# Graph layer on one Trainium2 core: weight matrix moved behind the aggregation, node features loaded a second time by column blocks

## Chip, cores and metric

One core of one Trainium2 chip. The metric is the device time of one execution in microseconds (us). The kernel before has a median of 228.22 us over 3 runs (225.65 to 228.54). The profiled execution took 227.54 us, of which 225.8 us are the span that the profile shows.

## What is computed

```python
h = relu(layernorm(x))            # x: 4096 x 64
support = h @ weight              # weight: 64 x 64
mask = (adj != 0)                 # adj: 4096 x 4096, float32, about 4 ones in a row
rank = cumsum(mask, axis=1); deg = rank[:, -1:]
k = minimum(deg, 100); pos = rank - (deg - k)
w = mask * where(pos > 0, 0.5 ** (k - pos), 0.0)
out = x + w @ support + bias
```

Each row of w holds powers of one half: 1 for the row's last neighbour, 1/2 for the one before it, and so on.

## The kernel before

**Tiling.** The 4096 rows of adj make four supers of 1024 rows, two for each of two streams (stream 0: supers 0 and 2, stream 1: supers 1 and 3). The columns make 32 blocks of 127 and a rest of 32, walked from the right edge to the left, since the weight of a neighbour depends on how many follow it. So a stream has 66 steps, 33 for each super. Stream 1 runs DELAY = 2 ticks behind stream 0. A program-wide list ENTRIES holds the 132 pairs of tick and stream; I number them entry 0 to 131. Entries 2k-2 and 2k-1 are tick k of stream 0 and of stream 1.

**One entry.** TensorE transposes eight 128x128 tiles of adj (upper halves of the float32 words, read as bf16) into tr_ps (`transpose`). VectorE turns them into a 0/1 mask (`mask`). TensorE multiplies the mask by a triangular matrix (`count`, two halves of 512 rows, g = 0 and 1), so that the PSUM tile cnt_ps holds exponents. ScalarE takes exp (`encode`, two halves) and writes the weights wts. VectorE reads the running count back from row 0 of wts and puts it in row 0 of the next block's mask (`carry`); the next count of this stream waits for it. TensorE then multiplies the weights by the block of sp, the 64 columns of support in a high and a low part (128 columns), and adds into acc_ps (`products`). Masks and transposes are made ahead (`following`, table NEAR), products behind (tables LAGS, FROM, FLUSH, DEFER, in MADE).

**Support.** x is loaded in row tiles (x_sb), one super at a time, and each is a set. VectorE sums and centres it into xc, ScalarE squares, VectorE sums squares, GpSimd takes the power -1/2 and scales (`scale`), TensorE transposes (`transpose_x`), ScalarE rectifies into h_t (`rectify`), VectorE copies the 32 columns shared by neighbouring sets (`overlap`), TensorE multiplies by the weight matrix (`multiply`, 65 matmuls), ScalarE and VectorE write the high and low parts (`high`, `low`). The tables SUM_AT to LOW_AT say after which entry each part is put in its engine's instruction order. All four sets are finished by entry 15.

**A super's end.** The accumulated 128 rows of acc_ps (64 high, 64 low) by 1024 are copied to SBUF (`copy_out`, `copy_last`), transposed by TensorE (`turn`), and added to x by VectorE in two additions for each group of four tiles (`add_rows`). The next super's first product waits for them. GpSimd has added the bias to x_sb before.

**Transfers.** SyncE issues the loads of adj: first small pieces (`columns(place, b0, b1)`, half a chunk or one block), then 28 chunks of four blocks (2 MB) into four buffers, each as soon as the last transpose of the chunk that it replaces is done. The lines that matter most:

```python
ENTRIES = [(k, st, k - st * DELAY) for k in range(STEPS + DELAY) for st in range(2) if 0 <= k - st * DELAY < STEPS]
pe.wait_ge(carry_ready, CARRIES[st, j - 1, g])       # count waits for the carry of its stream
pe.wait_ge(mask_ready, PLACES[AT[st, j - 1]] + 1)    # transpose waits for the mask that frees tr_ps
sp_.wait_ge(tr_done, PLACES[free] + 1)               # load waits for the transposes that free its buffer
```

Of the kernel before, what the change touches and what calls it, by code (L numbers as in the profile page):

```python
# [12 lines left out]
def decayed_neighbour_layer(nc, x, adj, weight, bias, out):  # L13

# [45 lines left out]
    LB = BLOCKS // SETS  # L60
# [7 lines left out]
    TURN_AT = (2, 11, 14, 23)  # L68
    RECTIFY_AT = (2, 11, 13, 23)
    OVERLAP_AT = (None, 4, 6, 8)  # L70
    MULTIPLY_AT = (2, 13, 16, 26)
    HIGH_AT = (5, 16, 19, 29)
    LOW_AT = (3, 8, 12, 14)
# [4 lines left out]
    assert TAIL == 32 and LB == 8 and SETS == 4  # L78
# [17 lines left out]
    with ctx:  # L96
# [8 lines left out]
        mask_tail = sb("mask_tail", [P, BR], BF16)  # L105
# [3 lines left out]
        xc = sb("xc", [P, 3, TILES, D], F32)  # L109
        scratch = sb("scratch", [P, 2, GR], F32)  # L110
        h_t = sb("h_t", [2 * D, 2, ROWS + TAIL], F32)
        stat = sb("stat", [P, 4, SETS, TILES], F32)
        power = sb("power", [P, TILES], F32)
        w_raw = sb("w_raw", [2 * D, D], F32)
        w_sb = sb("w_sb", [2 * D, D], F32)
        bias_sb = sb("bias_sb", [P, D], F32)
        ident = sb("ident", [P, P], F32)
# [5 lines left out]
        no_carry = sb("no_carry", [P, 1], F32)  # L123
# [6 lines left out]
        ht_zeroed = sem("ht_zeroed")  # L130
# [3 lines left out]
        fine_landed = [sem(f"fine_landed{i}") for i in range(2 * BUFS + 1)]  # L134
# [7 lines left out]
        ident_ready = sem("ident_ready")  # L142
        offset_ready = sem("offset_ready")
        no_carry_ready = sem("no_carry_ready")
        warm_ready = sem("warm_ready")
        cnt_tail_ready = sem("cnt_tail_ready")
        w_ready = sem("w_ready")
        x_summed = sem("x_summed")
        centred = [sem(f"centred{e}") for e in range(SETS)]
# [3 lines left out]
        scaled = [sem(f"scaled{e}") for e in range(SETS)]  # L153
        x_transposed = sem("x_transposed")
        ht_ready = sem("ht_ready")
        overlap_ready = sem("overlap_ready")
        sup_product = sem("sup_product")
# [9 lines left out]
        turned = [[sem(f"turned{st}{g}") for g in range(2)] for st in range(2)]  # L167
        x_biased = sem("x_biased")
        high_added = [[sem(f"high_added{st}{g}") for g in range(2)] for st in range(2)]
# [45 lines left out]
        def copy_of(st, g):  # L215

            return xc[:, g].rearrange("p t d -> p (t d)") if st else scratch[:, g]

        def first_block(e):
            return BLOCKS - (e + 1) * LB + 1  # L220

        def group(g):
            return slice(g * GR, (g + 1) * GR)

        def sup_ps(e):

            return acc_ps[:, 2 + e % 2].rearrange("p (b d) -> p b d", d=D)
# [11 lines left out]
        def _(sp_):  # L239
# [21 lines left out]


            columns(0, 0, 1).then_inc(fine_landed[8], 16)
            columns(0, 1, 2).then_inc(fine_landed[0], 16)
            load_x(2)
            columns(1, 0, 2).then_inc(fine_landed[2], 16)
            columns(0, 2, 4).then_inc(fine_landed[1], 16)
            load_x(1)
            columns(1, 2, 4).then_inc(fine_landed[3], 16)
            load_x(0)  # L270
            sp_.dma_start(bias_sb[:], bias.rearrange("(a d) -> a d", a=1).broadcast_to([P, D])).then_inc(bias_landed, 16)
            columns(2, 4, 6).then_inc(fine_landed[4], 16)
            columns(3, 4, 6).then_inc(fine_landed[6], 16)
            columns(2, 6, 8).then_inc(fine_landed[5], 16)
            columns(3, 6, 8).then_inc(fine_landed[7], 16)
            stored = []
            for i in range(BUFS, len(CHUNK_ORDER)):
                free = last_entry(*CHUNK_ORDER[i - BUFS])
                for row, at in LAST.items():
                    if at + 4 <= free and row not in stored:  # L280
                        store(*row)
                        stored.append(row)
                sp_.wait_ge(tr_done, PLACES[free] + 1)
                c = CHUNK_ORDER[i][2]
                columns(i, c * CB, (c + 1) * CB).then_inc(adj_landed[i % BUFS], 16)
            for row in LAST:
                if row not in stored and row != (1, 1):
                    store(*row)
# [8 lines left out]
        def _(pool):  # L297
# [12 lines left out]
            def scale(e, tiles):  # L310

                pool.wait_ge(sq_summed, e + 1)
                pool.tensor_scalar(stat[:, 2, e], stat[:, 2, e], D * EPS, None, ALU.add).then_inc(root_ready, 1)
                pool.wait_ge(root_ready, 2 * e + 1)
                pool.tensor_tensor(stat[:, 3, e], stat[:, 2, e], power[:], ALU.pow).then_inc(root_ready, 1)  # L315
                pool.wait_ge(root_ready, 2 * e + 2)
                for t in range(0, TILES, tiles):
                    at = xc[:, e % 3, t:t + tiles]
                    pool.tensor_tensor(at, at, per_row(stat[:, 3, e, t:t + tiles], D), ALU.mult).then_inc(scaled[e], 1)  # L319
# [11 lines left out]
            const(pool.memset(ident[:], 0.0))  # L331
            diagonal(ident[:], ALU.not_equal, 1.0)
            pool.sem_inc(ident_ready, 1)
# [6 lines left out]
            const(pool.memset(no_carry[:], 1.0))  # L340
            const(pool.memset(no_carry[0:1], 0.0))
            pool.sem_inc(no_carry_ready, 1)
            const(pool.memset(power[:], -0.5))
            scale(0, 4)
            pool.wait_ge(w_landed, 32)
            pool.tensor_scalar(w_sb[:], w_raw[:], 2.0 ** SHIFT * D ** 0.5, None, ALU.mult).then_inc(w_ready, 1)
            scale(1, 2)
            scale(2, 2)
            scale(3, 2)
# [383 lines left out]
```

## Time and profile before

| | us |
|---|---|
| median of 3 runs | 228.22 |
| profiled execution, its own time | 227.54 |
| its span | 225.8 |
| PE busy | 210.5 (93%) |
| ACT busy | 193.1 (85%) |
| DVE busy | 190.3 (84%) |
| POOL busy | 28.5 (13%) |
| moved by DMA | 69.68 MB, mean 309 GB/s |

PE is TensorE's matmuls, PEld its weight loads, DVE VectorE, ACT ScalarE, POOL GpSimd, SP SyncE (SPq its DMA queue). Matmuls are pipelined, so that back to back the distance between two starts, not the duration of one, is what one costs; the same holds for the other engines. "Idle before" is the engine's idle time just ahead of an instruction, with what ended it.

### The profile page before, as it was taken

The numbers are of one execution on the slowest core, as the hardware profiler recorded it, in microseconds if no ns is written. First come the engines' busy times: TensorE is split into PE (matmuls) and PEld (weight loads), VectorE is DVE, ScalarE is ACT, GpSimd is POOL, SyncE is SP. The second block draws the span as 40 slices with busy tenths as digits, with TensorE's granted clock in tenths as the row PEclk, the third lists the DMA queues.
The fourth block names the chain that finished last, engine by engine and source line by source line (L and its number), as shares of the span: only waits on it lengthen the run. The fifth ranks groups of instructions, "written<-read, shape, count | busy, mean of one in ns | idle before, by whom it ended". The sixth has DMA issues, their size and how long they took to land.

```text
span 225.8 us, 4533 instructions
## 1 busy us (share of the span) xinstructions
PE 210.5 (93%) x1722; PEld 132.5 (59%) x1722; DVE 190.3 (84%) x307; ACT 193.1 (85%) x289; POOL 28.5 (13%) x64
## 2 busy tenths in 40 slices
PE   6669889889999999999998999989999999999993
PEld 2355577666666666666655666556666666665552
DVE  7657968889999999999988799898999999999555
ACT  2446968889999999999999799979999999999860
POOL 5634558900000000000000000000000000000000
PEclk9988999999999999999999999999999999999999
DMA  7999999999799999999879699949999999900002
GB/s 191 344 352 352 346 377 386 377 355 354 277 389 347 387 361 391 368 391 376 287 286 361 233 394 387 383 173 350 388 389 384 389 384 392 335 7 0 3 0 94
DMA packets 40101, 69.68 MB, mean 309 GB/s; under 512 B 2064, under 2 KB 35088, under 8 KB 40080
## 3 DMA queue, kind: packets, MB, share of 16 engines
q1 hardware_dynamic: 39632, 68.96, 85.4%
q10 hardware_dynamic: 448, 0.43, 0.8%
q8 instruction: 14, 0.23, 0.4%
q14 instruction: 7, 0.06, 0.1%
HBM read 68.34 MB, written 1.05 MB: 307 GB/s over the span
## 4 chain that ended last, share of the span: by engine, by line
PE 77%; ACT 8%; DVE 7%; DMA 4%; SPq 2%; issue 1%; DVEq 0%
PE tr_ps L612 26%; PE acc_ps L644 24%; PE cnt_ps L629 22%; ACT wts L380 6%; DMA adj_sb<-in_adj 4%; PE acc_ps L587 3%; DVE mask_t L448 2%; DVE mask_t L466 2%; PE acc_ps L666 1%; DVE x_sb L517 1%; SPq L259 1%; SPq L248 1%; DVE x_sb L519 1%; ACT scratch L420 1%; PE acc_ps L653 1%
## 5 line engine op out<-in xcount | busy, mean ns | idle before, releaser
L380 ACT ACTIVATE wts<-cnt_ps,offset 128x512 fp32r<-128x512 f32 x264 | 179.8, 688 | 19.2 <-PE cnt_ps L629 15.6
L644 PE MATMUL acc_ps<-wts,sp 128*128 128x512 f32 x264 | 143.4, 560 | 1.5 <-DVE x_sb L519 1.5
L612 PE MATMUL tr_ps<-ident_h,adj_sb 128*128 128x128 bf16 x1056 | 103.5, 222 | 3.3 <-DVE mask_t L448 1.7
L612 PEld LDWEIGHTS tr_ps<-ident_h,adj_sb 128*128 128x128 bf16 x1056 | 62.3, 99 | 69.6 <-issue 42.4
L466 DVE TENSOR_SCALAR mask_t<-wts 1x1024 bf16<-1x1024 int32 x122 | 84.1, 690 | 21.2 <-ACT wts L380 12.6
L629 PE MATMUL cnt_ps<-mask_t,cnt_rest 128*128 128x512 bf16 x248 | 93.7, 380 | 3.3 <-DVE mask_t L466 1.2
L448 DVE TENSOR_SCALAR mask_t<-tr_ps 128x1024 bf16<-128x1024 bf16 x128 | 86.1, 674 | 3.7 <-PE tr_ps L612 3.2
L644 PEld LDWEIGHTS acc_ps<-wts,sp 128*128 128x128 f32 x264 | 49.9, 190 | 3.2 <-DVE x_sb L519 2.1
L629 PEld LDWEIGHTS cnt_ps<-mask_t,cnt_rest 128*128 128x128 bf16 x248 | 24.7, 100 | 7.1 <-DVE mask_t L466 3.1
L587 PE MATMUL acc_ps<-w_sb,h_t 128*128 128x64 f32 x64 | 10.0, 284 | 1.3 <-ACT h_t L398 1.3
L587 PEld LDWEIGHTS acc_ps<-w_sb,h_t 128*128 128x128 f32 x64 | 8.9, 200 | 1.7 <-ACT h_t L398 1.6
L363 POOL TENSOR_TENSOR x_sb<-x_sb,bias_sb 128x128 f32<-128x128 f32 x16 | 8.5, 568 | 0.3 <-POOL cnt_tail L354 0.3
L319 POOL TENSOR_TENSOR xc<-xc,stat 128x128 f32<-128x128 f32 (+1 forms) x14 | 7.2, 541 | 0.3
L398 ACT ACTIVATE h_t<-acc_ps 64x512 f32<-64x512 f32 x8 | 5.0, 621 | 2.3 <-PE acc_ps L574 2.2
L315 POOL TENSOR_TENSOR stat<-stat,power 128x8 f32<-128x8 f32 x4 | 6.7, 1670 | 0.3
L475 DVE TENSOR_REDUCE stat<-scratch 128x8 f32<-128x512 f32 x4 | 2.7, 676 | 2.8 <-ACT scratch L387 2.8
L566 PE MATMUL acc_ps<-mask_tail 128*128 128x512 bf16 x9 | 3.6, 584 | 1.5 <-DVE mask_tail L525 1.5
L387 ACT ACTIVATE scratch<-xc 128x512 f32<-128x512 f32 x4 | 2.5, 622 | 2.9 <-DVE xc L493 2.9
L517 DVE TENSOR_TENSOR x_sb<-acc_ps,x_sb 128x256 f32<-128x256 f32 x8 | 3.3, 414 | 1.7 <-PE acc_ps L653 1.7
L666 PE MATMUL acc_ps<-mask_tail 128*128 128x512 bf16 x15 | 4.8, 446 | 0.0
L519 DVE TENSOR_TENSOR x_sb<-acc_ps,x_sb 128x256 f32<-128x256 f32 x8 | 3.4, 425 | 0.3
L405 ACT ACTIVATE sp<-acc_ps,no_carry 128x512 fp32r<-128x512 f32 x4 | 2.7, 685 | 0.7 <-PE acc_ps L590 0.5
(61 smaller groups left out, 56.0 us busy)
## 6 DMA issues: line engine op xcount, KB each, us to landing
adj_sb<-in_adj SPq DMA_DIRECT2D x24, 2036.0 KB, 9.3
adj_sb<-in_adj SPq DMA_DIRECT2D x4, 2160.0 KB, 10.1
adj_sb<-in_adj SPq DMA_DIRECT2D x4, 1016.0 KB, 11.3
adj_sb<-in_adj SPq DMA_DIRECT2D x3, 1020.0 KB, 9.6
x_sb<-in_x SPq DMA_DIRECT2D x3, 256.0 KB, 9.0
out_x<-x_sb SPq DMA_DIRECT2D x3, 256.0 KB, 2.3
adj_sb<-in_adj SPq DMA_DIRECT2D x1, 512.0 KB, 5.1
adj_sb<-in_adj SPq DMA_DIRECT2D x1, 508.0 KB, 6.3
```

The lines of the kernel that those rows point to most:

```text
L315: pool.tensor_tensor(stat[:, 3, e], stat[:, 2, e], power[:], ALU.pow).then_inc(root_ready, 1)
L319: pool.tensor_tensor(at, at, per_row(stat[:, 3, e, t:t + tiles], D), ALU.mult).then_inc(scaled[e], 1)
L363: pool.tensor_tensor(at, at, bias_sb[:].unsqueeze(1).broadcast_to([P, 2, D]), ALU.add).then_inc(x_biased, 1)
L380: act.activation(wts[st][:, j % SLOTS[st], group(g)], cnt_ps[:, g], ACT.Exp, bias=offset[:, kind:kind + 1], scale=LN2).then_inc(wts_ready, 1)
L448: dve.tensor_scalar(dst, tr_ps[st][0:rows], 0.0, None, ALU.not_equal).then_inc(mask_ready, 1)
L466: dve.tensor_scalar(dst, fields, CAP, 2.0 ** -23, ALU.min, ALU.mult).then_inc(carry_ready, 1)
L519: dve.tensor_tensor(tiles_of(q, g), parts[:, :, 1], tiles_of(q, g), ALU.add).then_inc(rows_summed[st][g], 1)
L587: end = pe.matmul(acc_ps[:, 2 + e % 2, b * D:(b + 1) * D], h_t[:, e % 2, at:at + P], w_sb[:], start=True, stop=True)
L612: end = pe.transpose(tr_ps[st][:, t * P:(t + 1) * P], words[:, :, 1], ident_h[:])
L629: pe.matmul(cnt_ps[:, g], weights[:], counts[:, group(g)], start=True, stop=True).then_inc(counted, 1)
L644: end = pe.matmul(acc_ps[:, 2 * st + g], sp[:, BLOCKS - n], wts[st][:, j % SLOTS[st], group(g)], start=n == 0, stop=True, skip_group_check ...
L666: pe.matmul(acc_ps[:, 0], mask_tail[:, 0:P], mask_tail[:, group(0)], start=True, stop=True)
```

## The change

1. The weight matrix is no longer applied to the normalised x. sp now holds relu of the normalised x itself (high and low part), the accumulators hold w times that, and at a super's end 4 matmuls by w_sb for each group take the place of the 4 transposes of `turn`. w_sb is loaded into both halves of the partitions, so the same matmul adds the high and the low part, and `add_rows` has one addition instead of two. `transpose_x`, `rectify`, `overlap`, h_t, xc, ident, w_raw and the 65 matmuls go. The scale 2^SHIFT goes into the root.
2. x is loaded a second time, by column blocks, into xb: partition p holds row p of each block of 127. Five sets of 2, 7, 8, 8 and 8 blocks. VectorE sums and centres in place, ScalarE squares, GpSimd scales in place, ScalarE rectifies (`high`), VectorE writes the low part (`low`), both from SBUF. The rows x_sb, for the residual, are loaded later, behind chunks 9, 10, 19 and 20, and the bias is added after the last set.
3. The first 8 chunks' pieces are cut finer and in another order: six pieces of one block, then five of two. Set 0 is loaded behind the third piece, set 1 behind the fifth, set 2 behind the eighth, sets 3 and 4 behind chunks 4 and 8.
4. In an entry TensorE now runs count g = 0, both products, count g = 1 and then the eight transposes, instead of count, product, four transposes for g = 0 and again for g = 1.
5. Tables: products follow stream 0 by 3 ticks and stream 1 by 4 (before 1 and 7), with 8 and 8 buffers of wts (before 6 and 9); fewer filling matmuls; mask_tail once for each stream.

```diff
-    NEAR = (7, 4)
-    LAGS = (1, 7)
-    FROM = (4, 7)
-    FLUSH = 3
+    NEAR = (7, 3)
+    LAGS = (3, 4)
+    FROM = (5, 0)
+    FLUSH = 1
-    SLOTS = (6, 9)
-    SETS = SUPERS
+    SLOTS = (8, 8)
+    SETS = ((31, 33), (24, 31), (16, 24), (8, 16), (0, 8))
-    FILL = (3, 4, 4, 4, 0, 0, 0, 0)
+    FILL = (4, 1, 2, 1)
-    SUM_AT = (None, 0, 1, 4)
-    SQUARE_AT = (None, 3, 5, 13)
-    SQUARES_AT = (None, 0, 2, 6)
-    HIGH_AT = (5, 16, 19, 29)
-    LOW_AT = (3, 8, 12, 14)
+    SUM_AT = (None, 1, 4, 12, 30)
+    SQUARE_AT = (2, 7, 11, 29, 65)
+    SQUARES_AT = (1, 3, 7, 16, 33)
+    HIGH_AT = (6, 11, 24, 43, 79)
+    LOW_AT = (1, 5, 13, 21, 39)
+    PIECES = ((0, 0, 1), (0, 1, 2), (1, 0, 1), (0, 2, 3), (1, 1, 2), (0, 3, 4), (1, 2, 4), (2, 4, 6), (3, 4, 6), (2, 6, 8), (3, 6, 8))
+    SETS_AFTER = (2, 4, 7)
+    BLOCKS_AFTER = (4, 8)
+    ROWS_AFTER = (9, 10, 19, 20)
...
+            def load_blocks(e):
+                b0, b1 = SETS[e]
+                if b0 == 0:
+                    sp_.dma_start(xb[0:TAIL, 0], x[0:TAIL, :]).then_inc(xb_landed[e], 16)
+                    b0 = 1
+                lo = TAIL + (b0 - 1) * BC
+                sp_.dma_start(xb[1:P, b0:b1], x[lo:lo + (b1 - b0) * BC, :].rearrange("(b p) d -> p b d", p=BC)
+                              ).then_inc(xb_landed[e], 16)
...
+                act.activation(sp[:, set_of(e), 0:D], xb[:, set_of(e)], ACT.Relu).then_inc(high_ready, 1)
...
+                dve.scalar_tensor_tensor(sp[:, set_of(e), D:2 * D], xb[:, set_of(e)], 0.0, sp[:, set_of(e), 0:D],
+                                         ALU.max, ALU.subtract).then_inc(parts_ready, 1)
...
             def norm_work(i):
-                if i in OVERLAP_AT:
-                    overlap(OVERLAP_AT.index(i))
...
-                dve.tensor_tensor(tiles_of(q, g), parts[:, :, 0], tiles_of(q, g), ALU.add).then_inc(high_added[st][g], 1)
-                dve.wait_ge(high_added[st][g], s + 1)
-                dve.tensor_tensor(tiles_of(q, g), parts[:, :, 1], tiles_of(q, g), ALU.add).then_inc(rows_summed[st][g], 1)
+                dve.tensor_tensor(tiles_of(q, g), sums, tiles_of(q, g), ALU.add).then_inc(rows_summed[st][g], 1)
...
-                    end = pe.transpose(acc_ps[:, 2 * st + g, t * P:(t + 1) * P], copy_of(st, g)[:, t * P:(t + 1) * P], ident[:])
+                    end = pe.matmul(acc_ps[:, 2 * st + g, t * D:(t + 1) * D], copy_of(st, g)[:, t * P:(t + 1) * P], w_sb[:],
+                                    start=True, stop=True)
...
-                    for g in range(2):
-                        count(i, g)
-                        products(i, g)
-                        for nxt in ahead:
-                            transpose(nxt, g)
-                        norm_work(i, g)
+                    count(i, 0)
+                    products(i, 0)
+                    products(i, 1)
+                    count(i, 1)
+                    for nxt in ahead:
+                        transpose(nxt, 0)
+                        transpose(nxt, 1)
```

VectorE's order from the first statistics to about entry 3, in the kernel before (L471 sum, L493 centre, L475 sum of squares, L448 mask, L462 and L466 carry):

```order
L471 TENSOR_REDUCE stat<-x_sb 128x8
L493 SCALAR_TENSOR_TENSOR xc<-stat,x_sb 128x512
L475 TENSOR_REDUCE stat<-scratch 128x8
L448 TENSOR_SCALAR mask_t<-tr_ps 128x1024 x2
L462 TENSOR_SCALAR mask_t<-wts 1x512 x2
L471 TENSOR_REDUCE stat<-x_sb 128x8
L493 SCALAR_TENSOR_TENSOR xc<-stat,x_sb 128x512
L475 TENSOR_REDUCE stat<-scratch 128x8
L448 TENSOR_SCALAR mask_t<-tr_ps 128x1024
L462 TENSOR_SCALAR mask_t<-wts 1x512 x2
```

and in the changed kernel (L445 sum, L449 centre, L454 sum of squares, L458 low part, L423 mask, L437 and L441 carry):

```order
L445 TENSOR_REDUCE stat<-xb 128x2
L449 SCALAR_TENSOR_TENSOR xb<-stat,xb 128x128
L423 TENSOR_SCALAR mask_t<-tr_ps 128x1024 x2
L437 TENSOR_SCALAR mask_t<-wts 1x512 x2
L423 TENSOR_SCALAR mask_t<-tr_ps 128x1024
L437 TENSOR_SCALAR mask_t<-wts 1x512 x2
L423 TENSOR_SCALAR mask_t<-tr_ps 128x1024
L445 TENSOR_REDUCE stat<-xb 128x7
L449 SCALAR_TENSOR_TENSOR xb<-stat,xb 128x448
L454 TENSOR_REDUCE stat<-scratch 128x2
L458 SCALAR_TENSOR_TENSOR sp<-xb,sp 128x2x64
L423 TENSOR_SCALAR mask_t<-tr_ps 128x1024
```

The sum of squares of set 0 and its low part now stand directly behind one another on VectorE, ahead of the mask of entry 4 and the carry of entry 2.

TensorE's order in an entry of the steady part, in the kernel before (L629 count, L644 product, L612 transposes):

```order
L629 MATMUL cnt_ps<-mask_t,cnt_rest 128x512
L644 MATMUL acc_ps<-wts,sp 128x512
L612 MATMUL tr_ps<-ident_h,adj_sb 128x128 x4
L629 MATMUL cnt_ps<-mask_t,cnt_rest 128x512
L644 MATMUL acc_ps<-wts,sp 128x512
L612 MATMUL tr_ps<-ident_h,adj_sb 128x128 x4
```

and in the changed kernel (L561 count, L575 product, L544 transposes; the last row begins the next entry):

```order
L561 MATMUL cnt_ps<-mask_t,cnt_rest 128x512
L575 MATMUL acc_ps<-wts,sp 128x512 x2
L561 MATMUL cnt_ps<-mask_t,cnt_rest 128x512
L544 MATMUL tr_ps<-ident_h,adj_sb 128x128 x8
L561 MATMUL cnt_ps<-mask_t,cnt_rest 128x512
```

The first transpose of an entry moved behind both products and the second count.

TensorE's order at the end of the program, in the kernel before (L653 is `turn`):

```order
L644 MATMUL acc_ps<-wts,sp 128x512 x6
L629 MATMUL cnt_ps<-mask_t,cnt_rest 128x512 x2
L644 MATMUL acc_ps<-wts,sp 128x512 x4
L629 MATMUL cnt_ps<-mask_tail,cnt_tail 128x512 x2
L644 MATMUL acc_ps<-wts,sp 128x512 x5
L653 MATMUL acc_ps<-ident,scratch 128x128 x8
L644 MATMUL acc_ps<-wts,sp 128x512 x5
L653 MATMUL acc_ps<-ident,xc 128x128 x8
```

and in the changed kernel (L584 is the multiplication by w_sb):

```order
L575 MATMUL acc_ps<-wts,sp 128x512 x8
L561 MATMUL cnt_ps<-mask_t,cnt_rest 128x512 x2
L575 MATMUL acc_ps<-wts,sp 128x512 x6
L561 MATMUL cnt_ps<-mask_tail,cnt_tail 128x512 x2
L575 MATMUL acc_ps<-wts,sp 128x512 x2
L584 MATMUL acc_ps<-w_sb,scratch 128x64 x8
L575 MATMUL acc_ps<-wts,sp 128x512 x2
L584 MATMUL acc_ps<-w_sb,scratch 128x64 x8
```

Two products more stand ahead of each of the last two pairs of counts, and three fewer ahead of each group of L584.

## Rows read from the trace of the kernel before

**Rows 1.** Page, chain that ended last, shares by line.

```profile
PE tr_ps L612 26%; PE acc_ps L644 24%; PE cnt_ps L629 22%; ACT wts L380 6%; DMA adj_sb<-in_adj 4%; PE acc_ps L587 3%; DVE mask_t L448 2%; DVE mask_t L466 2%; PE acc_ps L666 1%; DVE x_sb L517 1%; SPq L259 1%; SPq L248 1%; DVE x_sb L519 1%; ACT scratch L420 1%; PE acc_ps L653 1%
```

**Rows 2.** Windows: PE, PEld, DVE, ACT, POOL busy (x), PEclk, DMA share, GB/s.

```profile
0.00:10.00 10.00, 6.81 (x34) 2.81 (x34) 6.51 (x12) 3.39 (x5) 5.67 (x24) 1.00 0.89 258
10.00:20.00 10.00, 7.46 (x52) 5.39 (x53) 6.35 (x12) 4.23 (x7) 4.96 (x8) 0.83 1.09 351
20.00:30.00 10.00, 8.89 (x71) 6.21 (x71) 9.50 (x16) 8.14 (x14) 3.83 (x6) 1.00 1.09 349
30.00:40.00 10.00, 9.06 (x92) 7.15 (x89) 7.58 (x14) 8.66 (x14) 8.39 (x17) 1.00 1.05 387
...
60.00:112.00 52.00, 52.00 (x446) 32.04 (x444) 47.39 (x75) 50.82 (x74) 0.00 (x0) 1.00 1.01 367
152.00:206.00 54.00, 54.00 (x464) 33.33 (x462) 49.01 (x77) 52.63 (x77) 0.00 (x0) 1.00 0.87 318
```

**Rows 3.** Windows of L380 (encode) alone: ACT busy (x), PEclk, DMA share, GB/s.

```profile
0.00:48.20 48.20, 19.72 (x30) 0.96 1.02 339
```

**Rows 4.** Timeline, start of the program: start, duration, instruction.

```profile
6.88 0.68 DVE L448 TENSOR_SCALAR mask_t<-tr_ps 128x1024 bf16<-128x1024 bf16 x1
8.11 1.27 ACT L380 ACTIVATE wts<-cnt_ps,offset 128x512 fp32r<-128x512 f32 x2 [1.87 <-PE cnt_ps L629]
...
48.23 4.05 ACT L380 ACTIVATE wts<-cnt_ps,offset 128x512 fp32r<-128x512 f32 x6
```

**Rows 5.** Groups by line, 0 to 50 us: busy us, mean ns, idle before.

```profile
L466 DVE TENSOR_SCALAR mask_t<-wts 1x1024 bf16<-1x1024 int32 x14 | 10.6, 755 | 3.5 <-ACT wts L380 3.3
...
L319 POOL TENSOR_TENSOR xc<-xc,stat 128x128 f32<-128x128 f32 (+1 forms) x14 | 7.2, 541 | 0.3
L315 POOL TENSOR_TENSOR stat<-stat,power 128x8 f32<-128x8 f32 x4 | 6.7, 1670 | 0.3
...
L481 DVE SCALAR_TENSOR_TENSOR sp<-acc_ps,no_carry,sp 128x512 fp32r<-128x512 f32 x4 | 2.9, 730 | 0.0
...
L475 DVE TENSOR_REDUCE stat<-scratch 128x8 f32<-128x512 f32 x4 | 2.7, 676 | 2.8 <-ACT scratch L387 2.8
...
L387 ACT ACTIVATE scratch<-xc 128x512 f32<-128x512 f32 x4 | 2.5, 622 | 2.9 <-DVE xc L493 2.9
```

**Rows 6.** Groups by line, 60 to 110 us.

```profile
L466 DVE TENSOR_SCALAR mask_t<-wts 1x1024 bf16<-1x1024 int32 x37 | 25.2, 681 | 4.6 <-ACT wts L380 1.5
...
L612 PEld LDWEIGHTS tr_ps<-ident_h,adj_sb 128*128 128x128 bf16 x286 | 16.4, 99 | 19.4 <-issue 11.8 <-DVE mask_t L448 7.6
```

**Rows 7.** Timeline of PE, 114.9 to 118.6 us: half entries without a wait.

```profile
114.99 0.40 PE L612 MATMUL tr_ps<-ident_h,adj_sb 128*128 128x128 bf16 x4
...
117.74 0.40 PE L612 MATMUL tr_ps<-ident_h,adj_sb 128*128 128x128 bf16 x4
```

**Rows 8.** DMA queues (packets, MB, share) and issues (KB, us to landing).

```profile
q1 hardware_dynamic: 39632, 68.96, 85.4%
q10 hardware_dynamic: 448, 0.43, 0.8%
...
adj_sb<-in_adj SPq DMA_DIRECT2D x1, 512.0 KB, 5.1
adj_sb<-in_adj SPq DMA_DIRECT2D x1, 508.0 KB, 6.3
```

**Rows 9.** Chain, the second issue of a load (start us, us).

```profile
1.49 0.64 SPq L248
```

**Rows 10.** Timeline behind stream 0's first super.

```profile
124.01 0.73 PE L644 MATMUL acc_ps<-wts,sp 128*128 128x512 f32 x2 [0.73 <-DVE x_sb L519]
```

**Rows 11.** Chain at the end of the program (start us, us).

```profile
213.67 1.44 PE acc_ps L644 x6
...
218.87 0.67 PE acc_ps L653 x4
...
221.24 0.63 DVE xc L523
221.91 0.67 PE acc_ps L653 x4
...
223.07 0.42 DVE x_sb L519
```

More of the change, by code:

```diff
@@ L129, in decayed_neighbour_layer @@
         tail_zeroed = sem("tail_zeroed")
-        ht_zeroed = sem("ht_zeroed")
+        xb_zeroed = sem("xb_zeroed")
+        xb_landed = [sem(f"xb_landed{e}") for e in range(len(SETS))]
         x_landed = [sem(f"x_landed{q}") for q in range(SUPERS)]
@@ L152, in decayed_neighbour_layer @@
         root_ready = sem("root_ready")
[L153 to L157, printed above, removed]
+        scaled = [sem(f"scaled{e}") for e in range(len(SETS))]
         high_ready = sem("high_ready")
@@ L260, in load_x @@
                               ).then_inc(x_landed[q], 16)
[L263 to L270, printed above, removed]
+            def load_blocks(e):
+                b0, b1 = SETS[e]
+                if b0 == 0:
[4 more added lines that the diff above has]
+                              ).then_inc(xb_landed[e], 16)
+            for at, piece in enumerate(PIECES):
+                columns(*piece).then_inc(fine_landed[at], 16)
+                if at in SETS_AFTER:
+                    e = SETS_AFTER.index(at)
+                    sp_.wait_ge(xb_zeroed, 3 if e else 1)
+                    load_blocks(e)
             sp_.dma_start(bias_sb[:], bias.rearrange("(a d) -> a d", a=1).broadcast_to([P, D])).then_inc(bias_landed, 16)
[L272 to L275, printed above, removed]
+            for h in range(2):
+                sp_.dma_start(w_sb[h * D:(h + 1) * D], weight[:, :]).then_inc(w_landed, 16)
             stored = []
@@ L600, in transpose @@
                     if n < BLOCKS:
-                        if j == 0 and st == 0:
-                            pe.wait_ge(fine_landed[2 * BUFS], 16)
-                        elif place < BUFS:
-                            pe.wait_ge(fine_landed[2 * place + k // 2], 16)
+                        if place < BUFS:
+                            piece = [at for at, (of, b0, _) in enumerate(PIECES) if (of, b0) == (place, n)]
+                            if piece:
+                                pe.wait_ge(fine_landed[piece[0]], 16)
                         elif k == 0:
@@ L624, in count @@
                         pe.wait_ge(carry_ready, CARRIES[st, j - 1, g])
-                    weights, counts = (cnt_tail, mask_tail) if n == BLOCKS else (cnt_rest, mask_t[st][:, n % 2])
+                    weights, counts = (cnt_tail, mask_tail[st][0:TAIL + 1]) if n == BLOCKS else (cnt_rest, mask_t[st][:, n % 2])
                 if i:
                     pe.wait_ge(wts_ready, 2 * i + g - 1)
-                pe.matmul(cnt_ps[:, g], weights[:], counts[:, group(g)], start=True, stop=True).then_inc(counted, 1)
+                pe.matmul(cnt_ps[:, g], weights[0:counts.shape[0]], counts[:, group(g)], start=True, stop=True).then_inc(counted, 1)
             def products(i, g):
```

211 lines of the change are left out of this document (65 added, 146 removed).

## Prediction

> **What bounds the kernel now.** I read the chain of waits first. Its lines are TensorE's three kinds of work, transposes, products and counts, with 72% of the span between them; ScalarE's exp has 6%, the loads of adj 4% [rows 1]. The reader is to see there that no single wait rules, and that TensorE's work itself is most of the chain.
>
> The table by stretches says where that holds [rows 2]. From 60 to 112 us and from 152 to 206 us TensorE is never idle. ScalarE has 74 and 77 instructions there, two an entry, so that an entry takes 52/37 = 1.405 and 54/38.5 = 1.403 us. Up to 40 us TensorE is busy only 68 to 91% of the time, while the loads run at 258 to 387 GB/s. Only 30 of the 264 encodes have run by 48.2 us, and the six that start at 48.23 us belong to entries 15 to 17 [rows 3, 4], so entry 16 begins at 48.23 + 1.4 = 49.6 us. At 1.40 us an entry, 16 entries are 22 us: the start costs some 27 us more than the steady pace.
>
> In the steady part four half entries in a row run from 114.99 to 117.74 us, 0.6875 us each or 1.375 an entry [rows 7]. The pace of 1.40 is 0.027 more. The groups of 60 to 110 us say why: weight loads of the transposes were idle 7.6 us behind VectorE's mask, in part a gap that is there anyway [rows 6]. So the kernel has three parts: a start bound by latency, a steady part bound by TensorE with a small wait for a mask, and ends of supers.
>
> **The change, part by part. The start.** It removes 65 matmuls by the weights, 16 transposes, 8 rectifying passes and 3 copies; none of it was on the steady path, all of it in the first 50 us. It adds waits on VectorE. I follow the changed order by hand, with durations from the rows: mask 0.6, carry 0.6 to 0.7, a pair of encodes 1.27 [rows 4], a square 0.62, sums of squares 0.68, low 0.73, root on GpSimd 1.67, a scaling pass over two blocks 0.54 [rows 5].
>
> Entry 0. The first mask now stands behind the sum and the centring of set 0, whose load is behind three pieces of 0.5 MB. The first two pieces were issued at 0.80 and 1.49 us and landed 5.1 and 6.3 us later, at 5.9 and 7.8 us [rows 8, 9], with 0.26 MB of x between them; 1.6 MB then land at about 9.2 us. So the first mask starts at 9.7 us instead of 6.88, and entry 0's encodes at 10.6 instead of 8.11 [rows 4].
>
> Entries 2 to 4. VectorE does the statistics of set 1, then the sum of squares of set 0 (end 17.7), and then waits for set 0's low part: on GpSimd 0.3, the root (1.67 for 8 columns; for 2 it lies between 0.4 and 1.67, I take 1.0) and 0.6, then ScalarE's high 0.3, so until 19.9. Behind that low part stand the mask of entry 4 and the carry of entry 2, and entry 4's counts wait for that carry. Entry 4 encodes at 21.5 us. Entries 5 and 6. ScalarE waits at entry 5 for set 1's scaling (root ending 25.0, four passes until 27.0), and VectorE for ScalarE: entry 6 at 27.6. From there VectorE carries mask and carry, 1.3 us an entry, with one sum, centring or low part in every second entry: entry 8 at 30.1, 10 at 33.6, 12 at 36.5, 14 at 39.8, 16 at 44.1 us. That is 5.5 us ahead of 49.6.
>
> Of it I take off 1.5 for the clock: before, the granted clock fell to 0.83 in the mean from 10 to 20 us, with PE busy 7.5 of 10 us [rows 2]. Now TensorE has less work there, so a longer stretch at the lower level (1.2 GHz) is to be expected; six links of the chain get some 0.25 us longer each. The start gives 4.0 us; bounds 0 (every wait as above, root at 1.67, clock low until 25 us) and 7.
>
> The loads must keep up. By 10, 20, 30 and 40 us 2.6, 6.1, 9.6 and 13.5 MB had moved [rows 2]. Chunk 4, which entry 12's transposes need, is the megabyte up to 11.0 and comes at 33.7 by that curve. Add 1.5 for finer pieces and the blocks of x and 1.5 from the last byte to the landing: 36.7 against 37.5 us on TensorE. It fits with nothing to spare.
>
> **x by column blocks.** These are 4,096 rows of 256 bytes, and no row of the trace shows such a load alone. Below, at the bytes' mean rate (68.96 MB in 39632 packets at 85.4% of 16 engines is 1740 bytes in 78 ns), one costs 11.5 ns. Above, at the mean of the second queue (0.8% of 16 engines' span over 448 packets), 64 ns [rows 8]. The nearest row is the 508-byte piece: 1.9 us between two landings for 1024 packets on 16 engines, 30 ns. I take 25 ns. Sets 0 to 2 are 2,159 packets, 3.4 us (bounds 1.6 and 8.6); before, three of the four loads of x, 0.8 MB, took 2.2 us there.
>
> **Behind entry 16.** Before, all sets were done by then. Now set 3's sum of squares, high and low and all of set 4 lie in the steady part: some 4 us of VectorE (six passes at 0.6 to 0.73) and 2.5 of ScalarE (four at 0.62) [rows 5], beside TensorE. VectorE has 39 instruction slots of 1.2 us in entries of 1.4, so 0.2 is free in each; a pass of 0.6 costs 0.2 to 0.4, two in a row 0.8. That is +2.2 us (bounds +0.5 and +4). GpSimd's 16 bias additions come here as well. Where GpSimd was busy, a carry took 755 ns in the mean, later 681 [rows 5, 6]; six carries by 0.074 is +0.4.
>
> The page SBUF — State Buffer of the Trainium skill (Who interferes with whom) says more: a VectorE instruction with two SBUF inputs blocks against a GpSimd instruction that reads SBUF. Centring and low now both read SBUF twice. No run here shows it yet. If each of ten such passes waited out half of GpSimd's 0.54, the sum would be 2.7 us more, 224.5 instead of 221.8; without it the sum stays.
>
> **Steady part.** The transposes wait for the mask that frees their PSUM tile. They now come behind two products and a count, 0.45 us later in the entry, while that mask was late by under 0.1. The wait goes; next late is the carry, with some 0.2 us to spare. 88 entries (60 to 112, 124 to 144, 152 to 206 us) by 0.027: -2.4 us (bounds -3.5 and 0, or above it, see the rivals).
>
> **Ends of supers.** Two in the middle: matmuls with 64 columns cost what the transposes did, both limited by the loading of weights. One addition for a group instead of two takes away most of the 0.73 us that TensorE waited for L519 [rows 10], twice: -1.0 (bounds -1.5, 0).
>
> **The end.** From 218.87 us the chain is transposes 0.67, additions, the copy 0.63 at 221.24, transposes 0.67, additions until 223.5 [rows 11]. Four matmuls of 64 columns are 0.45, and one addition of 0.42 goes in each of two places on the chain: -1.5. Two products more ahead of each last pair of counts (six took 1.44, [rows 11]) delay them by 0.5: in all -1.0 (bounds -1.7, 0).
>
> **Sum.** -4.0 + 2.2 + 0.4 - 2.4 - 1.0 - 1.0 = -5.8 us. The profiled execution's own 227.54 becomes 221.8 (span 220.0). It stands 0.7 below the median of 228.22, within the runs' spread, and I correct nothing for that.
>
> **Rivals.** First: the start gives nothing. For it: VectorE and ScalarE now wait in order at entries 1 and 5 for a chain through GpSimd that took 4 us a set, and the first mask is 2.8 us late. Against it: 65 matmuls and 8 passes are gone. With 0 for the start, 225.8 us.
>
> Second: the start is paced by the loads alone. For it: before, loads waited for nothing until 50 us, and the sets' chains might hide each other. Entry 16 then gains 6.0, the later sets cost 1.6 in all, ends give 2.7, the pace 2.7: -9.8, 217.7 us. Against it: VectorE's queue, counted above.
>
> Third, the slower side: packets of 256 bytes cost 64 ns. The place is TensorE's wait for chunk 4 at entry 12. Sets 0 to 2 take 5.2 us more, of which 0.8 is spare: +4.4. Sets 3 and 4 (1,937 packets) bring 4.7 more just where the loads have no lead, of which I count 4. That gives 230.2 us. It ends above the time before from about 50 ns a packet on. Against it: the 508-byte packets took 30.
>
> **How the numbers follow.** Forecast 51%, first rival 20%, second 22%, third 7%. The forecast's own range is 219.5 to 224.5. The range for 8 in 10 goes from 216.5, a microsecond under the second rival, to 227.0, a microsecond over the first. Faster by over 2% means under 223.7, about what a measurement of this kernel tells from no change: the second rival and 44 of the forecast's 51, 66%. Slower by over 2%, above 232.8, is the tail of the third, 4%. The rest, 30%, lies within.
>
> **What would show it.** First mask near 9.7 us; VectorE idle some 2 us ahead of the first L458; entry 16's encodes (the 33rd) near 45.6 us; 1.375 to 1.39 us an entry between 60 and 110 us, with hardly any wait of transposes for masks; no TensorE wait over 0.3 us for additions; a chain of 4.0 us from the last exp to the last addition. It is wrong if transposes wait for adj beyond entry 12, if TensorE waits for carries in the steady part (pace above 1.40), or if entry 16 begins after 48 us.

## The result and the profile after

The changed kernel takes 276.83 us (median of 4 runs, 276.38 to 278.28) beside 227.58 for the kernel before on the same chip. The ratio is 1.219, 95% interval 1.209 to 1.229. The prediction was 221.8, with a range up to 227.0. The profiled span is 274.8 us. A ratio, here and below, leaves out executions more than 1.5% above the fastest of the same kernel, which were slower at a lower granted clock of TensorE.

The page of the changed kernel first: the 40 slices, then the costliest groups with what ended their idle time.

```profile
PEclk9757575599955999759999999999999999999998
DMA  7612900993089940899999999999799999970002
GB/s 202 163 40 66 329 19 18 310 358 121 21 287 389 385 173 18 312 389 385 389 388 392 388 382 326 388 350 383 278 377 371 381 386 380 390 279 2 0 0 76
...
PE 29%; DVE 24%; DMA 19%; SPq 18%; ACT 6%; issue 2%; DVEq 0%
...
L544 PE MATMUL tr_ps<-ident_h,adj_sb 128*128 128x128 bf16 x1056 | 86.9, 229 | 36.8 <-DMA adj_sb<-in_adj 21.9
...
L445 DVE TENSOR_REDUCE stat<-xb 128x8 f32<-128x512 f32 (+2 forms) x5 | 3.0, 593 | 39.0 <-DMA xb<-in_x 39.0
```

The chain that ended last was 77% TensorE before; now transfers and their issue have 37% of it. In four places, one for each of sets 1 to 4, the traffic falls to 18 to 66 GB/s for a slice or two of 6.9 us (the load of set 0 is too short to fill a slice). The kernel before had no such slice ahead of its last transfers; its lowest is 173 GB/s. VectorE alone waited 39.0 us for xb, in five waits. One of these places, from 38 to 48 us, by windows (PE, PEld, DVE, ACT, POOL busy, PEclk, DMA share, GB/s):

```profile
38.00:48.00 10.00, 0.00 (x0) 0.00 (x0) 0.00 (x0) 0.00 (x0) 2.29 (x9) 0.66 0.08 18
```

and by the DMA view of the same stretch:

```profile
DMA packets 708, 0.18 MB, mean 18 GB/s; under 512 B 708, under 2 KB 708, under 8 KB 708
...
q1 hardware_dynamic: 708, 0.18, 8.0%
```

Nothing moves there but packets of 256 bytes, one every 14 ns, with 8% of sixteen engines busy, 1.3 of them. That is one engine whose packets overlap a little: a packet takes 18 ns (8% of 16 by 14 ns) and the next one starts 14 ns after it. No load of adj moves beside them. SyncE itself stands in the issue of the next one, which takes 17.98 us here:

```profile
29.36 17.98 SPq L242 DMA_DIRECT2D adj_sb<-in_adj  x1
```

Behind the five loads of xb that issue took 5.1, 13.9, 18.0, 19.8 and 14.9 us; that of the first piece of adj took 0.65. L242 has 15% of the chain that ended last. The engines' timeline shows who waits for it (last brackets: idle before, and what ended it):

```profile
49.23 0.69 DVE L445 TENSOR_REDUCE stat<-xb 128x8 f32<-128x512 f32 x1 [11.54 <-DMA xb<-in_x]
...
51.30 1.03 PE L544 MATMUL tr_ps<-ident_h,adj_sb 128*128 128x128 bf16 x8 [13.35 <-DVE mask_t L423]
...
117.59 1.04 PE L544 MATMUL tr_ps<-ident_h,adj_sb 128*128 128x128 bf16 x8 [8.93 <-DMA adj_sb<-in_adj]
```

So the load of a set of x stops the program in two ways. VectorE reaches the set's sum in its order and stands there, with masks and carries behind it (11.54 us for set 2), and TensorE's next transposes wait for a mask. Or the chunk of adj behind it is late (8.93 us at 117.59, behind set 4).

Away from these places the changed kernel is good: from 200 to 240 us the starts of its encodes are 1.36 us an entry apart, where the kernel before took 1.40 [rows 2].

### The profile page after: what moved, and what is told of

Same layout as the page of the kernel before. It is cut to its first block, busy times and chain, and to the rows that moved or that the text cites. A ratio compares the mean times of both kernels' runs of the same rounds, so it can differ in the third digit from the quotient of the medians.

```text
span 274.8 us, 4364 instructions
## 1 busy us (share of the span) xinstructions
PE 212.9 (77%) x1635; PEld 142.8 (52%) x1665; DVE 186.3 (68%) x301; ACT 185.6 (68%) x282; POOL 31.2 (11%) x64
## 4 chain that ended last, share of the span: by engine, by line
PE 29%; DVE 24%; DMA 19%; SPq 18%; ACT 6%; issue 2%; DVEq 0%
DMA adj_sb<-in_adj 19%; SPq L242 15%; DVE mask_t L441 13%; DVE mask_t L423 10%; PE acc_ps L575 10%; PE cnt_ps L561 8%; PE tr_ps L544 8%; ACT wts L374 6%; PE acc_ps L584 3%; SPq L262 1%; SPq L272 1%; DVE xb L485 1%; ACT scratch L396 1%; SPq L274 0%; DVEq L440 0%
## 5 line engine op out<-in xcount | busy, mean ns | idle before, releaser
L544 PE MATMUL tr_ps<-ident_h,adj_sb 128*128 128x128 bf16 x1056 | 86.9, 229 | 36.8 <-DMA adj_sb<-in_adj 21.9
L575 PE MATMUL acc_ps<-wts,sp 128*128 128x512 f32 x264 | 107.2, 492 | 10.5 <-DVE mask_t L441 10.4
L544 PEld LDWEIGHTS tr_ps<-ident_h,adj_sb 128*128 128x128 bf16 x1056 | 75.4, 104 | 57.4 <-DMA adj_sb<-in_adj 25.1
L441 DVE TENSOR_SCALAR mask_t<-wts 1x1024 bf16<-1x1024 int32 x122 | 84.1, 689 | 22.9 <-ACT wts L374 16.7
L423 DVE TENSOR_SCALAR mask_t<-tr_ps 128x1024 bf16<-128x1024 bf16 x128 | 86.3, 674 | 14.4 <-PE tr_ps L544 14.2
L561 PE MATMUL cnt_ps<-mask_t,cnt_rest 128*128 128x512 bf16 x221 | 88.6, 407 | 4.6 <-DVE mask_t L441 1.9
L575 PEld LDWEIGHTS acc_ps<-wts,sp 128*128 128x128 f32 x264 | 51.3, 196 | 5.6 <-issue 0.9
L561 PEld LDWEIGHTS cnt_ps<-mask_t,cnt_rest 128*128 128x128 bf16 x248 | 24.8, 101 | 52.7 <-ACT wts L374 28.4
L445 DVE TENSOR_REDUCE stat<-xb 128x8 f32<-128x512 f32 (+2 forms) x5 | 3.0, 593 | 39.0 <-DMA xb<-in_x 39.0
L325 POOL TENSOR_TENSOR xb<-xb,stat 128x128 f32<-128x128 f32 (+1 forms) x17 | 8.4, 521 | 0.4
L584 PE MATMUL acc_ps<-w_sb,scratch 128*128 128x64 f32 x64 | 7.9, 276 | 0.6 <-ACT scratch L396 0.6
L584 PEld LDWEIGHTS acc_ps<-w_sb,scratch 128*128 128x128 f32 x64 | 7.6, 192 | 1.0 <-ACT scratch L396 0.9
L321 POOL TENSOR_TENSOR stat<-stat,power 128x8 f32<-128x8 f32 (+2 forms) x5 | 7.6, 1512 | 0.4
L561 PE MATMUL cnt_ps<-mask_t,cnt_first 128*128 128x512 bf16 x6 | 2.9, 546 | 5.1 <-DVE mask_t L423 5.1
L475 DVE TENSOR_TENSOR x_sb<-acc_ps,x_sb 128x256 f32<-128x256 f32 x8 | 3.2, 413 | 3.7 <-PE acc_ps L584 3.5
L524 PE MATMUL acc_ps<-mask_tail 128*128 128x512 bf16 x9 | 4.0, 631 | 1.5 <-DVE mask_tail L481 1.5
L458 DVE SCALAR_TENSOR_TENSOR sp<-xb,sp 128x512 fp32r<-128x512 f32 (+2 forms) x5 | 3.1, 622 | 2.9 <-ACT sp L386 2.9
L561 PEld LDWEIGHTS cnt_ps<-mask_t,cnt_first 128*128 128x128 bf16 x8 | 0.8, 113 | 6.4 <-DVE mask_t L423 5.6
```

Source lines behind the costliest of these rows:

```text
L321: pool.tensor_tensor(root, at, power[:, 0:b1 - b0], ALU.pow).then_inc(root_ready, 1)
L325: pool.tensor_tensor(xb[:, b:to], xb[:, b:to], per_row(stat[:, 3, b:to], D), ALU.mult).then_inc(scaled[e], 1)
L423: dve.tensor_scalar(dst, tr_ps[st][0:rows], 0.0, None, ALU.not_equal).then_inc(mask_ready, 1)
L441: dve.tensor_scalar(dst, fields, CAP, 2.0 ** -23, ALU.min, ALU.mult).then_inc(carry_ready, 1)
L524: pe.matmul(acc_ps[:, 0], mask_tail[0][:, 0:P], mask_tail[0][:, group(0)], start=True, stop=True)
L544: end = pe.transpose(tr_ps[st][:, t * P:(t + 1) * P], words[:, :, 1], ident_h[:])
```

## Experiments

### The load cut in 112 and 15 partitions

Two theories. A: a transfer whose outermost size is 127 is not spread over the 16 engines but runs on one, and the later loads queue behind it. B: rows of 256 bytes are slow wherever they go.

```diff
-                sp_.dma_start(xb[1:P, b0:b1], x[lo:lo + (b1 - b0) * BC, :].rearrange("(b p) d -> p b d", p=BC)
-                              ).then_inc(xb_landed[e], 16)
+                rows = x[lo:lo + (b1 - b0) * BC, :].rearrange("(b p) d -> p b d", p=BC)
+                sp_.dma_start(xb[1:113, b0:b1], rows[0:112]).then_inc(xb_landed[e], 16)
+                sp_.dma_start(xb[113:P, b0:b1], rows[112:BC]).then_inc(xb_landed[e], 16)
```

Expected: 

> The changed kernel, each load of x by column blocks cut in two, 112 and 15 partitions, same 256-byte rows, same values. Theory A (a transfer over 127 partitions runs on one of the 16 DMA engines, 18 GB/s, and the loads of adj queue behind it): the loss goes, time 215 to 225 us, no stretch under 100 GB/s before 60 us. Theory B (256-byte rows are slow wherever they go): nothing changes, 270 us or more. If the late order of VectorE (my first rival) is a cause as well: 225 to 245.

Measured: 227.38 us, ratio to before 0.9996 (0.9956 to 1.0036). The same bytes in the same packets, and 49 us are gone. A holds against B. In the first 60 us its page shows no slice below 180 GB/s:

```profile
GB/s 180 284 288 311 345 352 323 382 387 385 336 369 389 388 387 385 389 392 388 373 346 353 389 327 384 241 391 373 390 368 388 384 392 387 294 0 3 0 0 93
```

But it is not 215 to 225 us either; it lies in the third range, which stood for a part played by the late order of VectorE. What is left of the change gives nothing. I call this the cut kernel. The next three runs try theory A further, the others take the cut kernel apart. Some of these ran on other chips, each beside the kernel before, so they are compared by their ratios to it.

### Cut in 63 and 64

```diff
+                sp_.dma_start(xb[1:64, b0:b1], rows[0:63]).then_inc(xb_landed[e], 16)
+                sp_.dma_start(xb[64:P, b0:b1], rows[63:BC]).then_inc(xb_landed[e], 16)
```

Expected: 

> The same loads cut in 63 and 64 partitions. Theory A, with the number of engines the largest divisor up to 16: 63 partitions run on 9 engines, 64 on 16, so the time is within 3 us of the cut 112 and 15. Theory B: 270 us. If any cut that isn't near 128 partitions stays on one engine: 240 to 275.

One run, 232.66 us, 5.3 above the cut kernel's median. No stretch stands still. Its trace says more than the time. There is a moment, 21.6 to 21.8 us, in which nothing but x moves, packets of 256 bytes all:

```profile
DMA packets 127, 0.03 MB, mean 163 GB/s; under 512 B 127, under 2 KB 127, under 8 KB 127
...
q1 hardware_dynamic: 127, 0.03, 71.4%
```

That is nine times the 18 GB/s and nine times the 8.0% above: the part of 63 partitions runs on 9 engines. The last exp ends 2.8 us later than in the cut kernel (220.74 against 217.97), which is the "within 3 us". The other 2.5 us lie behind it, where the granted clock is 0.50 (1.2 GHz) from 224 us on and was 1.00 in the cut kernel's profiled execution; TensorE had been busy 1.37 of the 2 us before it fell. That part is no price of the loads.

### 127 partitions, long packets

This kernel's blocks hold other rows of x, so its output isn't the reference's.

```diff
-                sp_.dma_start(xb[1:P, b0:b1], x[lo:lo + (b1 - b0) * BC, :].rearrange("(b p) d -> p b d", p=BC)
+                sp_.dma_start(xb[1:P, b0:b1], x[lo:lo + (b1 - b0) * BC, :].rearrange("(p b) d -> p b d", p=BC)
```

Expected: 

> The changed kernel with its 127-partition loads kept, but each partition reading 7 or 8 rows that lie together in memory (1.8 to 2 KB a packet), so that the blocks hold other rows of x than they should. Theory A: one engine at some 24 GB/s, nearly as slow, 255 to 275 us. Theory B: packets are long, the time falls to 220 to 228.

One run, 266.98 us. 4,064 packets of 256 bytes have become 635 of 512 to 2,048, and most of the loss is still there, 39.6 of 49.5 us: the count of partitions is the cause, the packets' size a small part. From 36.2 to 38.8 us again nothing else moves, at 25 GB/s:

```profile
DMA packets 32, 0.07 MB, mean 25 GB/s; under 512 B 0, under 2 KB 0, under 8 KB 32
```

### One such load in the kernel before

```diff
             columns(1, 0, 2).then_inc(fine_landed[2], 16)
+            sp_.dma_start(extra[1:P], x[0:8 * BC, :].rearrange("(b p) d -> p b d", p=BC)).then_inc(extra_landed, 16)
```

Expected: 

> The kernel before with one load of 8 blocks over 127 partitions added behind the third piece of adj, read by nobody. Theory A: 1016 packets at 14 ns on one engine are 14 us in which that engine's share of each later piece waits, so 8 to 14 us slower than before. Theory B with 30 ns a packet on 16 engines: 2 us of transfers, at most 2 us slower.

242.42 us, ratio 1.067 (1.062 to 1.073): 14 us by the medians, 15 by the ratio, for a transfer of 260 KB that nobody reads, a little above what A said. In its trace SyncE stands 18.53 us in the issue of the next load of adj, and TensorE waits for that load; the other waits of this length are of engines that wait for TensorE:

```profile
5.69 18.53 SPq L250 DMA_DIRECT2D adj_sb<-in_adj  x1
...
29.61 1.89 PE L616 MATMUL tr_ps<-ident_h,adj_sb 128*128 128x128 bf16 x16 [15.98 <-DMA adj_sb<-in_adj]
```

1016 packets by 14 ns are 14.2 us. So it is not the load's own bytes that are missed but all that stands behind it on SyncE. The changed kernel's five loads have 4,064 packets over 127 partitions, 57 us by the same price, of which 49 were lost.

### TensorE's old order in the cut kernel

```diff
-                    count(i, 0)
-                    products(i, 0)
-                    products(i, 1)
-                    count(i, 1)
-                    for nxt in ahead:
-                        transpose(nxt, 0)
-                        transpose(nxt, 1)
+                    for g in range(2):
+                        count(i, g)
+                        products(i, g)
+                        for nxt in ahead:
+                            transpose(nxt, g)
```

Expected: 

> The kernel with loads cut 112 and 15, and TensorE's order inside an entry as before the change (count, product, four transposes, twice). If the new order is what takes the wait for the mask away: 2 to 4 us slower than the cut kernel (229.5 to 231.5), and an entry costs 1.40 us in 150 to 200 us instead of 1.36. If the new tables (LAGS, NEAR) do it: the same time, 227 to 228.

233.62 us, ratio to before 1.022 (1.017 to 1.027), 2.3 points above the cut kernel, some 5 us: more than expected. Between the two profiled executions (spans 232.4 and 225.6 us) the last exp is 4.4 us later, and 2.4 more lie behind it, at a granted clock of 0.50 to 0.55 from 224 to 230 us. An entry costs 1.41 us from 150 to 200 us, against 1.36. Transposes wait for the mask again (24.8 us of weight-load idle in 79 places, by its waits).

### The multiplication by the weights done twice

```diff
-                for t in range(GT):
+                for t in 2 * list(range(GT)):
```

Expected: 

> The cut kernel with every matmul by w_sb at a super's end done twice, same values. If the eight matmuls of a super cost TensorE 1.9 to 2.0 us each time, as the trace of the cut kernel shows, and lie on the path: 2 of 1.9 at the end and 2 of 1.0 to 1.9 in the middle, 5.5 to 7.5 us slower (233 to 235). If they cost the 1.04 us of the transposes that they replaced, as I predicted: 3 to 4 us slower. If those in the middle are covered: 4.

Four runs took 234.29, 234.79, 240.42 and 241.11 us. The ratio, of the first two, is 1.027 (1.022 to 1.033), 2.8 points or 6.3 us above the cut kernel, which is what the first reading said. The profiled execution is the one of 240.42; its last exp ends 4.0 us later than the cut kernel's (221.94 against 217.97), twice the 1.95 us of the ends in the middle, and behind it the granted clock is 0.50. The cut kernel's two super ends in the middle:

```profile
127.09 1.95 PE L585 MATMUL acc_ps<-w_sb,scratch 128*128 128x64 f32 x16
...
139.27 1.95 PE L585 MATMUL acc_ps<-w_sb,scratch 128*128 128x64 f32 x16
```

where the kernel before has this (one of two):

```profile
120.64 1.04 PE L653 MATMUL acc_ps<-ident,scratch 128*128 128x128 f32 x8
```

Eight matmuls by the float32 weights leave 16 records, two each; eight transposes leave eight. I had taken a row of four records (0.45 us) for four matmuls, and it was two. In the same way the 65 matmuls that the change is said to remove are 33: the program of the kernel before has eight a set and one more.

### More filling matmuls

```diff
-    FILL = (4, 1, 2, 1)
+    FILL = (12, 4, 4, 2, 10)
```

Expected: 

> The cut kernel with more filling matmuls in the first five entries (12, 4, 4, 2, 10 instead of 4, 1, 2, 1, 0), in places where TensorE waits. If the lower clock from 10 to 25 us costs what I took off for it: granted clock 1.0 up to 20 us and 1 to 2 us faster (225.5 to 226.5). If the start is bound by VectorE and ScalarE whatever the clock: 227 to 228. If the fills stand in the way: 228 to 230.

226.93 us, ratio 0.997 (0.993 to 1.001), against 0.9996 for the cut kernel: no difference that this measurement tells. The clock did what was asked, 1.00 from 10 to 20 us instead of 0.66, and entry 4 encodes 1.4 us sooner (21.19 against 22.59 us). Most of it is given back before entry 16 (46.58 against 46.84): transposes wait for adj, twice ahead of entry 16 and once behind it, where the cut kernel waits 0.81 us at 45.97.

```profile
39.16 0.62 PE L545 MATMUL tr_ps<-ident_h,adj_sb 128*128 128x128 bf16 x8 [1.27 <-DMA adj_sb<-in_adj]
45.71 0.62 PE L545 MATMUL tr_ps<-ident_h,adj_sb 128*128 128x128 bf16 x8 [0.73 <-DMA adj_sb<-in_adj]
51.06 0.62 PE L545 MATMUL tr_ps<-ident_h,adj_sb 128*128 128x128 bf16 x8 [1.10 <-DMA adj_sb<-in_adj]
```

### Later high and low parts

```diff
-    HIGH_AT = (6, 11, 24, 43, 79)
-    LOW_AT = (1, 5, 13, 21, 39)
+    HIGH_AT = (6, 14, 24, 43, 79)
+    LOW_AT = (3, 7, 13, 21, 39)
```

Expected: 

> The cut kernel with the low part of set 0 moved from VectorE's entry 1 to entry 3, and high and low of set 1 from entry 5 to entry 7. If VectorE's and ScalarE's waits in order for GpSimd's chain (2.0 and 2.5 us in the trace of the cut kernel) lie on the path of the start: entry 16 begins 2 to 4 us earlier and the time is 223.5 to 225.5. If the loads of adj pace the start: the transposes wait for adj instead and the time stays at 226.5 to 228.

228.56 us, ratio 1.003 (1.000 to 1.006): no gain. The wait of 2.0 us was gone, but entry 8's products now waited 2.4 us for set 1's low part, with its second count behind them, and ScalarE stood 4.55 us. The granted clock was 0.66 from 20 to 40 us besides, against 0.89 and 0.94 in the cut kernel. A table entry of mine was wrong, so this run decides nothing about the loads; the next one does.

### Both together, one entry earlier

```diff
-    FILL = (4, 1, 2, 1)
-    HIGH_AT = (6, 11, 24, 43, 79)
-    LOW_AT = (1, 5, 13, 21, 39)
+    FILL = (12, 4, 4, 2, 10)
+    HIGH_AT = (6, 12, 24, 43, 79)
+    LOW_AT = (3, 6, 13, 21, 39)
```

Expected: 

> The cut kernel with the extra filling matmuls, low of set 0 at entry 3, and high and low of set 1 at entry 6 (one entry earlier than in the run that moved them to 7, where the first products waited 2.4 us for them). If VectorE's order paces the start: entry 16 begins 2 us earlier than in the cut kernel and the time is 224 to 225.5. If the loads pace it: transposes wait for adj up to 60 us by as much as the start gains, and the time stays at 226 to 227.

227.59 us, ratio 1.000 (0.997 to 1.004). The waits at entries 5 and 6 are shorter: entry 12 encodes 1.9 us sooner than in the cut kernel (36.75 against 38.66 us). Entry 16 does so 1.0 us later (47.86 against 46.84), with this wait for adj between them, so the loads pace this start:

```profile
39.58 0.62 PE L545 MATMUL tr_ps<-ident_h,adj_sb 128*128 128x128 bf16 x8 [2.19 <-DMA adj_sb<-in_adj]
```

### The new order alone, in the kernel before

```diff
-                    for g in range(2):
-                        count(i, g)
-                        products(i, g)
-                        for nxt in ahead:
-                            transpose(nxt, g)
-                        norm_work(i, g)
+                    count(i, 0)
+                    products(i, 0)
+                    products(i, 1)
+                    norm_work(i, 0)
+                    count(i, 1)
+                    for nxt in ahead:
+                        transpose(nxt, 0)
+                        transpose(nxt, 1)
+                    norm_work(i, 1)
```

Expected: 

> The kernel before with one part of the change alone: count, both products, count, eight transposes in an entry. If the order by itself takes away the wait of transposes for the mask: 1.36 to 1.38 us an entry in the steady part and 2 to 4 us faster than before (224 to 226). If it needs the new tables of lags: no change, 227 to 229.

222.75 us (222.07 to 223.52), ratio 0.978 (0.974 to 0.982): 5 us faster than before, the fastest kernel of the study, with one part of the change and none of the rest. From 60 to 110 us the transposes' weight loads no longer wait, for the mask or for issue [rows 6: 7.6 and 11.8 us]; the only wait in the view of that stretch is for ScalarE:

```profile
PEld cnt_ps L629 <- ACT wts L380: 10.2, 37, 0.3
```

Its chain in the steady part is ScalarE's encodes back to back:

```profile
200.66 0.01 issue
200.67 1.35 ACT wts L380 x2
202.02 0.01 issue
202.03 1.35 ACT wts L380 x2
```

1.36 us an entry. Its windows beside those of the cut kernel (same columns as [rows 2]); first this kernel:

```profile
60.00:110.00 50.00, 50.00 (x446) 34.62 (x444) 47.08 (x75) 49.61 (x75) 0.00 (x0) 1.00 1.03 377
150.00:200.00 50.00, 50.00 (x444) 34.90 (x444) 47.16 (x74) 49.64 (x75) 0.00 (x0) 1.00 0.92 340
```

then the cut kernel:

```profile
60.00:110.00 50.00, 47.54 (x412) 32.79 (x416) 46.94 (x74) 47.68 (x72) 10.15 (x14) 1.00 1.06 381
150.00:200.00 50.00, 49.72 (x436) 34.69 (x443) 47.09 (x75) 49.70 (x75) 0.00 (x0) 1.00 0.96 352
```

From 150 to 200 us they are alike. From 60 to 110 us the cut kernel's TensorE is idle 2.5 us; there it still makes set 4, and GpSimd makes eight of its 16 additions of the bias.

## Why the prediction was wrong

**The step that failed** is the price of x by column blocks. I divided its packets over 16 engines: "I take 25 ns. Sets 0 to 2 are 2,159 packets, 3.4 us (bounds 1.6 and 8.6)." A packet was cheaper than I took, 14 ns, but all of a load's packets ran on one engine: set 1 (889) 12.4 us, each set of eight blocks 14.2, and meanwhile SyncE could not issue the next load. Both bounds had the same assumption in them, that every load is spread as adj's is; the kernel before had no load with an odd number of partitions to show otherwise. The third rival had the place (TensorE waiting for adj) and the sign, and too small a price: 64 ns over 16 engines are 4 ns a packet, against 14; I gave it 7%.

The Trainium skill has the rule, on the page DMA: Bandwidth & Descriptors, section Why a DMA increments its semaphore by 16 and not by 1: the number of engines is the largest up to 16 that divides the outermost size on both sides of the transfer, and 127 partitions give 1. The runs agree for 127 (18 GB/s, 14 to 15 us a load), for 112 with 15 (no loss), and for 63 (163 GB/s, nine times as much). By that rule the loss could have been foretold.

**What became of the rest.** The cut kernel shows the other terms without the loss. The starts of the encodes divide its profiled execution and those of its two neighbours; the forecast's terms are laid on the same stretches (us, less the kernel before):

| stretch | forecast | cut kernel | new order alone |
|---|---|---|---|
| to entry 16 | -4.0 | -2.6 | -0.3 |
| entries 16 to 60 | +1.6 | +2.7 | -2.0 |
| entries 60 to 88, two ends of supers | -1.4 | +0.5 | -0.3 |
| entries 88 to 124 | -1.0 | -1.7 | -1.7 |
| from entry 124 on | -1.0 | +0.8 | -0.5 |
| sum | -5.8 | -0.3 | -4.7 |

**The start.** The hand-followed order held well once the loads were cut: first mask 9.7 us predicted, 9.55 in the cut kernel; entry 0 encodes at 10.6 and 10.78; entry 4 at 21.5 and 22.59; entry 16, 45.6 and 46.84. The kernel before begins entry 16 at 49.48, so 2.6 us of the 4.0 came. The 1.5 us for the clock were seen (1.4 sooner at entry 4 with more filling), but taking them away bought nothing by the end. The loads had no lead: chunk 4, for which the working had 36.7 us, was issued at 27.20 in the cut kernel and landed 12.1 us later, at 39.3. "It fits with nothing to spare" was the truer sentence than the forecast.

**Behind entry 16** I put +2.6 us, and this is the term that ate the gain. Entries 16 to 60 take 64.5 us in the cut kernel and 59.8 with the new order alone: 4.7 more. The cut kernel waits there 1.06 us at 51.29 and 0.43 at 75.12 for adj, and its products 0.95 us at 72.28 and 0.53 at 86.21 behind VectorE's carry (mask_t L442), beside the passes of the late sets. How the 4.7 us divide between loads, late sets and GpSimd was not tried. Of the 2.7 us that the prediction put down to VectorE and GpSimd blocking each other nothing is seen on VectorE: the centring at 25.90 us runs beside GpSimd's scaling and takes 0.69 us, as every one of its size did before.

**The steady part** was right in sign and cause, and too small: -2.4 predicted, about -5 measured, in both directions (order alone into the kernel before 0.978, old order into the cut kernel 1.022 against 1.000). The term was 88 entries by 0.027. With the order alone an entry takes 1.36 instead of 1.404, 0.044 less, and the 108 entries from 16 to 124 take 152.2 us instead of 156.1. My floor of 1.375 us an entry was not one: with the weight loads' waits gone TensorE keeps up with ScalarE's 1.36.

**Ends of supers**: -1.0 predicted. The wait for the addition is gone (no idle time ahead of the products in the cut kernel), 0.73 us each, but the multiplication costs 1.95 instead of 1.04, 0.9 each. By these rows the two nearly cancel, and the doubled multiplication bears the price out. But entries 60 to 88, which hold both ends, take 44.2 us instead of 43.7; taken off at 1.36 and 1.405 an entry, that leaves 6.1 us for two ends instead of 4.3. TensorE now waits 0.49 us ahead of a count at each (126.42 and 138.60), and the rest was not taken apart.

**The end**: -1.0 predicted. From the last encode's end to the last addition's end the kernel before took 5.15 us (218.34 to 223.49, [rows 11] for its last steps), the cut kernel 5.4 (217.98 to 223.36), where I had said 4.0: one addition less in two places, 0.9 us of matmuls more in two.

**The rivals.** The first, that the start gives nothing in the end, is what the cut kernel shows, for another reason (loads, not VectorE). The second, loads as the pace, names what holds the cut kernel's start, but saw a gain in it. Neither has the mechanism of the 49 us, and none of the signs that the prediction named would have told it from dear packets: "transposes wait for adj" fits both.

## What to carry to other kernels

Look at the outermost size of every new transfer before its bytes: a load over 127 partitions ran on one engine and kept SyncE from issuing what stood behind it, 14 to 15 us for 260 KB, and cutting it in 112 and 15 gave all of it back. When a change has several parts, time them alone: here a reordering of one loop, worth 2.2%, was buried under the rest. And before a start is made shorter, count how much lead its loads have; here more filling, alone and with later low parts, brought entries 4 to 12 forward by 1.2 to 1.9 us, and it turned into waits for adj.

## What the runs showed beyond that

A bound from both sides is worth little when both ends share an assumption: mine differed by a factor of five, and the truth lay nine times above the value I took (14 ns a packet against 25 over 16) and three and a half times above the upper bound. Packets of 256 bytes as such were cheap, 14 ns each on one engine that works alone, half of the 30 ns of a 508-byte one with 16 at work. A standing queue shows in the issue: the time that SyncE takes to issue a load, 0.65 us or 18, says whether the one ahead of it is in the way.
